# Layer-norm and graph attention: six of eight row groups split before the transpose, and transposed by the DMA engines

### Which function is being tuned?

```
h  = max(layernorm(x), 0)                  # 4096 x 512
# layer 0
node_att = softmax(h @ node_w, over rows)
g  = h @ edge_w                            # 512 x 512 weight
e  = where(adj > 0, g @ g.T, -9e15)
support  = h @ weight                      # 512 x 512 weight
x  = x + (adj * node_att * softmax(e)) @ support + bias
# layer 1
x  = x + relu(adj @ max(layernorm(x), 0) @ weight1)
```

### Which lines change?

Groups 0 and 1 stay as they were. For groups 2 to 7 the relu and the split are made on the normalised rows as they lie, in a new area (h_hl) of four tiles with hi and lo: ScalarE makes hi and VectorE lo, one tile at each of the four products for g of the group before, where they split a bank before. SyncE then issues one DMA transpose for each tile (128 rows of 1,024 16-bit elements, hi and lo together) straight into hT. TensorE's transposes of these groups are gone; it waits ahead of the first product of a group for its four DMA transposes. The loops of all four engines are written out.

```diff
+        h_hl = shared[:, 4096:8192].rearrange("p (t h n) -> p t h n", t=GT, h=2)
 SyncE
-            with sp.Fori(0, (GROUPS - 2) // 2) as s:
...
+            def load_xg(g):
+                sp.wait_ge(h_made, (g - 1) * GT)
+                sp.dma_start(xg[:, g % 2], x_groups[g]).then_inc(xg_in[g % 2], 16)
+
+            def transpose_hg(g, slot):
+                for t in range(GT):
+                    sp.wait_ge(h_lo_made, (g - SPLIT_FROM) * GT + t + 1)
+                    if t == 0:
+                        sp.wait_ge(s_done, (g - 1) * GT)
+                    if t == 0 and slot == 2:
+                        sp.wait_ge(logits_made, (GROUPS - 1) * GT)
+                    sp.dma_start_transpose(hT[slot][:, :, :, t * P:(t + 1) * P].rearrange("p h k n -> p (h k) n"),
+                                           h_hl[:, t].rearrange("p h n -> p (h n)")).then_inc(hT_in[g % 2], 16)
+
+            for g in range(SPLIT_FROM, GROUPS):
+                load_xg(g)
+                if g >= SPLIT_FROM + 2:
+                    transpose_hg(g - 2, g % 2)
...
+            transpose_hg(GROUPS - 2, 0)
             sp.wait_ge(h_made, TILES)
             load_adj(0)
             load_adj(1)
             load_x(0)
-            sp.wait_ge(hT_done, GROUPS * KD)
+            transpose_hg(GROUPS - 1, 2)
 ScalarE
+            def h_hi_of(g, t):
+                act.wait_ge(h_made, g * GT + GT)
+                if t == 0 and g > SPLIT_FROM:
+                    act.wait_ge(hT_in[(g - 1) % 2], (g - SPLIT_FROM + 1) // 2 * GT * 16)
+                nc.scalar.activation(h_hl[:, t, 0], hg[g % 2][:, t], ACT.Relu).then_inc(h_hi_made, 1)
...
-                        hT_hi(g + 1, m, ahead)
+                        h_hi_of(g + 1, m)
 VectorE
+            def h_lo_of(g, t):
+                dve.wait_ge(h_hi_made, (g - SPLIT_FROM) * GT + t + 1)
+                nc.vector.scalar_tensor_tensor(out=h_hl[:, t, 1], in0=hg[g % 2][:, t], scalar=0.0, in1=h_hl[:, t, 0],
+                                               op0=ALU.max, op1=ALU.subtract).then_inc(h_lo_made, 1)
...
-                        hT_lo(g + 1, m, ahead)
+                        h_lo_of(g + 1, m)
 TensorE
-                    if ahead is not None and not first:
-                        transpose_h(g + 1, m, ahead)
-                    if m == 0:
+                    if m == 0 and g < SPLIT_FROM:
                         pe.wait_ge(hT_lo_made, g * KD + KD)
+                    if m == 0 and g >= SPLIT_FROM:
+                        pe.wait_ge(hT_in[g % 2], g // 2 * GT * 16)
...
-            with pe.Fori(0, (GROUPS - 4) // 2) as s:
-                project(s * 2 + 1, 1, 0)
-                project(s * 2 + 2, 0, 1)
-            project(GROUPS - 3, 1, 0)
-            project(GROUPS - 2, 0, 1)
-            project(GROUPS - 1, 2, None, supports=False)
+            for g in range(GROUPS - 1):
+                project(g, g % 2)
+            project(GROUPS - 1, 2, supports=False)
```

More of the change, by code:

```diff
@@ L15 @@
 GT = 4
+SPLIT_FROM = 2
 GROUPS = TILES // GT
@@ L293, in build_program @@
         hT_lo_made = sem("hT_lo_made")
+        h_hi_made = sem("h_hi_made")
+        h_lo_made = sem("h_lo_made")
+        hT_in = [sem("hT_in0"), sem("hT_in1")]
         g_done = sem("g_done")
@@ L609, in hT_hi @@
                 act.wait_ge(hT_done, g * KD + k + 1)
-                if slot == 2 and k == 0:
-                    act.wait_ge(logits_made, (GROUPS - 1) * GT)
                 wait_from(act, s_done, (g - 1) * GT)
                 nc.scalar.activation(hT[slot][:, 0, k], hT_ps[k % 2], ACT.Relu).then_inc(hT_hi_made, 1)
+            def h_hi_of(g, t):
[3 more added lines that the diff above has]
+                nc.scalar.activation(h_hl[:, t, 0], hg[g % 2][:, t], ACT.Relu).then_inc(h_hi_made, 1)
             def s_hi_of(j, t):
@@ L620, in project @@
             def project(g, ahead, supports=True):
-                first = isinstance(g, int) and g == 0
+                first = g == 0
                 for m in range(KD):
                     if ahead is not None and not first:
-                        hT_hi(g + 1, m, ahead)
+                        h_hi_of(g + 1, m)
                     act.wait_ge(g_done, g * KD + m + 1)
@@ L638, in _ @@
             hi_of_weight(w1_hl[:, 0].rearrange("p k n -> p (k n)"), stage_w1, w1_in)
-            with act.Fori(0, (GROUPS - 4) // 2) as s:
-                project(s * 2 + 1, 0)
-                project(s * 2 + 2, 1)
+            for g in range(1, GROUPS - 3):
+                project(g, 1 - g % 2)
             project(GROUPS - 3, 0)
@@ L906, in project @@
                             add_logits(0, 0, t)
-                    if isinstance(g, int) and g >= GROUPS - 2:
+                    if g >= GROUPS - 2:
                         if g == GROUPS - 2:
@@ L913, in project @@
                     dve.wait_ge(xg_in[slot], x_count)
-                    dve.wait_ge(hT_done, g * KD + KD)
+                    if g < SPLIT_FROM:
+                        dve.wait_ge(hT_done, g * KD + KD)
+                    else:
+                        dve.wait_ge(h_lo_made, (g - SPLIT_FROM + 1) * GT)
                     gather_stats(g + 2, slot)
@@ L921, in project @@
                     s_lo_of(g * GT + t, t)
-                    if isinstance(g, int) and g == GROUPS - 3:
+                    if g == GROUPS - 3:
                         add_logits(g + 1, 1 - slot, t)
@@ L948, in _ @@
                   w1_hl[:, 0].rearrange("p k n -> p (k n)"), w_lo_made)
-            with dve.Fori(0, (GROUPS - 4) // 2) as s:
-                project(s * 2 + 1, 1, 0, s * 16 + 32)
-                project(s * 2 + 2, 0, 1, s * 16 + 48)
+            for g in range(1, GROUPS - 3):
+                project(g, g % 2, 1 - g % 2, (g // 2 + 2) * 16)
             project(GROUPS - 3, 1, 0, GROUPS // 2 * 16)
@@ L1215, in support, with project @@
                 product(s_ps[t % 2], lambda a, k: hT[slot][:, a, k, rows], lambda b, k: w_hl[:, b, k, :], s_done)
-            def project(g, slot, ahead, supports=True):
-                first = isinstance(g, int) and g == 0
+            def project(g, slot, supports=True):
+                first = g == 0
                 for m in range(KD):
-                    if ahead is not None and not first:
-                        transpose_h(g + 1, m, ahead)
-                    if m == 0:
+                    if m == 0 and g < SPLIT_FROM:
                         pe.wait_ge(hT_lo_made, g * KD + KD)
+                    if m == 0 and g >= SPLIT_FROM:
+                        pe.wait_ge(hT_in[g % 2], g // 2 * GT * 16)
                     wait_from(pe, g_lo_made, g * KD + m - 1)
@@ L1238, in _ @@
             pe.wait_ge(w_lo_made, 1)
-            project(0, 0, 1)
-            with pe.Fori(0, (GROUPS - 4) // 2) as s:
-                project(s * 2 + 1, 1, 0)
-                project(s * 2 + 2, 0, 1)
-            project(GROUPS - 3, 1, 0)
-            project(GROUPS - 2, 0, 1)
-            project(GROUPS - 1, 2, None, supports=False)
+            for g in range(GROUPS - 1):
+                project(g, g % 2)
+            project(GROUPS - 1, 2, supports=False)
             def make_scores(i, c):
```

### Where does the old version spend its time?

How to read it: one execution, slowest core, us unless ns; L and a number is a source line. 1 busy time by engine, 2 the same in 40 slices (tenths; PEclk the granted TensorE clock), 3 DMA queues, 4 the chain that set the end, 5 groups by cost and what they waited for, 6 DMA issues and landing times.

```text
span 1824.2 us, 23829 instructions
## 1 busy us (share of the span) xinstructions
PE 1784.8 (98%) x8618; PEld 854.4 (47%) x8618; DVE 985.2 (54%) x2103; ACT 720.2 (39%) x1130; POOL 68.2 (4%) x80
## 2 busy tenths in 40 slices
PE   6999989999999999999999999999999999999998
PEld 3444544444544554444444444444444444444444
DVE  7766366556666666766666767676752333331000
ACT  3322364444544455445645545453531322220000
POOL 0000000000000000000000000000000000000000
PEclk9999999999999999999999999999999999999999
DMA  5112177777878878998898998999989999999300
GB/s 181 41 44 75 57 182 181 201 186 191 196 186 201 213 189 198 225 223 214 192 228 202 224 239 192 237 220 255 220 193 249 300 317 310 308 304 254 89 17 23
DMA packets 570874, 353.76 MB, mean 194 GB/s; under 512 B 445328, under 2 KB 509584, under 8 KB 558480
## 3 DMA queue, kind: packets, MB, share of 16 engines
q1 hardware_dynamic: 570768, 352.40, 76.8%
HBM read 161.22 MB, written 82.05 MB: 133 GB/s over the span
## 4 chain that ended last, share of the span: by engine, by line
PE 82%; DMA 5%; DVE 4%; ACT 3%; issue 3%; SPq 2%; POOL 0%; DVEq 0%; ACTq 0%; POOLq 0%
PE banks L1280 28%; PE banks L1197 27%; PE banks L1328 24%; PE banks L1203 3%; DMA probs<-scores_scratch 1%; ACT probs L659 1%; SPq L424 1%; DVE shared L834 1%; DMA arena<-shared 1%; DMA scores_scratch<-scoresT_sb 1%; DVE probs L998 1%; ACT shared L699 1%; DMA arena<-scoresT_sb 1%; DMA x_sb<-in_x 0%; DVE stats L854 0%
## 5 line engine op out<-in xcount | busy, mean ns | idle before, releaser
L1280 PE MATMUL banks<-s_hi,arena 128*128 128x512 f16 x2048 | 625.2, 380 | 0.0
L1280 PE MATMUL banks<-s_lo,arena 128*128 128x512 f16 x1024 | 389.2, 380 | 0.0
L1280 PEld LDWEIGHTS banks<-s_hi,arena 128*128 128x128 f16 x2048 | 201.0, 98 | 237.8 <-issue 2.9
L1197 PE MATMUL banks<-gT_lo,gT_hi 128*128 128x512 f16 (+1 forms) x576 | 209.7, 366 | 0.0
L1197 PE MATMUL banks<-gT_hi,gT_lo 128*128 128x512 f16 (+1 forms) x576 | 209.7, 366 | 0.0
L1197 PE MATMUL banks<-gT_hi 128*128 128x512 f16 (+1 forms) x576 | 209.4, 366 | 0.2 <-DVE chunk_max L998 0.2
L834 DVE SCALAR_TENSOR_TENSOR shared<-probs,shared 128x512 f16<-128x512 f32 x236 | 163.1, 696 | 83.8 <-ACT shared L699 83.7
L699 ACT ACTIVATE shared<-probs 128x512 f16<-128x512 f32 x236 | 147.9, 628 | 134.4 <-DMA arena<-shared 117.9
L1007 DVE TENSOR_TENSOR probs<-probs,arena 128x512 f32<-128x512 f32 x256 | 175.5, 686 | 42.4 <-ACT probs L659 42.0
L1328 PE MATMUL banks<-gT_hi,arena 128*128 128x512 f16 x512 | 194.0, 379 | 0.0
L1328 PE MATMUL banks<-gT_lo,arena 128*128 128x512 f16 x512 | 194.0, 379 | 0.0
(11 more groups left out here) (98 smaller groups left out, 1701.1 us busy)
## 6 DMA issues: line engine op xcount, KB each, us to landing
arena<-in_adj SPq DMA_DIRECT2D x64, 1024.0 KB, 6.3
s_lo<-in_adj SPq DMA_DIRECT2D x32, 1024.0 KB, 9.7
scores_scratch<-scoresT_sb SPq DMA_DIRECT2D x112, 256.0 KB, 2.7
probs<-scores_scratch SPq DMA_DIRECT2D x112, 256.0 KB, 3.7
adj_scratch<-shared SPq DMA_DIRECT2D x64, 256.0 KB, 5.6
adj_scratch<-shared SPq DMA_DIRECT2D x32, 512.0 KB, 5.6
arena<-in_x SPq DMA_DIRECT2D x8, 1024.0 KB, 5.3
x_sb<-in_x SPq DMA_DIRECT2D x32, 256.0 KB, 3.6
```

The lines of the kernel that those rows point to most:

```text
L1197: last = nc.tensor.matmul(bank, stationary(a, k), moving(b, k), start=(k == 0 and n == 0), stop=(k == KD - 1 and n == 2))
L1280: last = nc.tensor.matmul(att_ps[i % 2], pT[:, c, h, b, :], s[:, j, :], start=(j == 0 and m == 0), stop=(j == TILES - 1 and m == 2))
```

### What were the times without the change?

| | before |
|---|---|
| median of three runs | 1823.85 us |
| the profiled execution | 1825.88 us, span 1824.2 us |
| TensorE busy (PE), whole span | 1784.8 us, 98% |
| VectorE (DVE), ScalarE (ACT) busy | 985.2 us, 720.2 us |
| 90 to 120 us of the span: PE, DVE, ACT busy | 29.71, 18.89, 9.72 us |
| 120 to 150 us: PE, DVE, ACT busy | 29.71, 20.70, 8.73 us |
| share of the DMA engines busy in these two stretches | 0.23, 0.00 |
| granted TensorE clock in both | 1.00 of full speed |

### What happened to the run time?

Change in run time: -0.61%.

The changed kernel takes 1812.74 us (median of four runs, 1808.41 to 1814.66) against 1823.82 us (median of four, 1821.39 to 1826.04): a ratio of 0.9939, with a 95% interval from 0.9922 to 0.9956, so 11.1 us faster (8.0 to 14.2 us).

What follows compares the result with a forecast made beforehand. TensorE was taken to bound the stage (busy 29.71 of 30 us); shedding 24 blocks at 0.43 us gains 10.3 us, with nothing from the loops and no late arrival, giving 1813.5 us, range 1809 to 1819 us.

Steps and rivals of the forecast that it cites:

- The price of a block: TensorE, first stage: four transposes cost 0.43 us, though shown as 0.60; 24 blocks in six groups make 10.3 us.
- The arrival of hT: DMA transposes, first stage: last tile lands at 14 to 15 us of a 21.1 us group, 6 us to spare.
- The rival: Transposes sharing the loads' queue: 6 us each, 3 us late in six groups, 18 us waits, 1831 us; slower: chance 0.05.
- The loops: First stage: no idle time of TensorE seen at the loops' ends, so writing them out should give nothing.
- the wait of 0.29 us: TensorE's wait for the supports' lo half, first stage: hangs on VectorE's statistics and should stay, 0.29 us.
- The later stages: After the first stage: they begin earlier by the same time, and their loads move with them.

### Why was the prediction right?

The prediction was 1813.5 us; 1812.74 us was measured. The main cause is that TensorE bounded the first stage and was rid of 24 blocks of four 32-bit transposes. The stage ends 10.52 us earlier (first matmul of the scores at 180.72 us, 191.24 before), and the kernel is 11.1 us faster.

- **The price of a block.** The prediction took 0.43 us, from the distance of two blocks (3.02 us) less 12 matmuls (2.60 us), and not the 0.60 us that a row shows for a block, part of which overlaps the matmuls behind it. 24 blocks made 10.3 us. This held: group 5, which no loop had contained, went from 22.59 to 20.84 us, 0.44 us for each of its four blocks. With the same 24 blocks put back on TensorE as work that nobody reads, and hT still coming by DMA, the distance was 3.03 us again, the scores began at 190.16 us and the kernel took 1827.7 us (the kernel before 1824.8 us). ScalarE's and VectorE's other way of splitting is therefore worth nothing by itself.
- **The arrival of hT.** The prediction had the last tile at 14 to 15 us of a group of 21.1 us, with 6 us to spare. It lands at about 13.7 us of 20.85 us (121.6 less 107.94), with 7 us to spare; TensorE never waits for it. The rival, four transposes that need 6 us each, fell: with every transpose issued twice the kernel took 1813.92 us and TensorE still waited for none. The slack does end: issued twice and all held until the last split, the transposes came 2.65 us late at each of six groups, the scores began at 198.70 us and the kernel took 1825.73 us in a single run.
- **The loops and the wait of 0.29 us: here two steps were wrong, and small.** The prediction read no idle time at the loops' ends, gave their writing-out nothing, and expected VectorE's statistics to keep TensorE's wait for the supports' lo half. But the wait stood in the looped groups 1 to 4 only; group 5, outside the loop, had none. With the loops alone written out the four waits vanished and the four groups became 1.4 us shorter in all. In the loop ScalarE and VectorE, with addresses that follow its count, each started 0.1 us later at a hand-over; that the address is the reason is likely, but not shown by itself.
- **What kept the sum right all the same, in part luck.** Two small things went the other way. Without its transposes TensorE reaches group 1's products sooner than VectorE is ready: two new waits of 0.33 us. And the products of group 0 took 12.34 us (19.83 to 32.17) against 11.81 us before, for which the change gives no reason: with the blocks put back they took 11.86 us. So 24 blocks (10.5 us) and the loops (1.4 us) less 0.66 us and 0.53 us make 10.7 us, where 10.52 us was measured.
- **The later stages: right on the whole, but not step by step.** The prediction had them begin earlier by the same time. From row 3 to row 19 of the long stage, every row lasts equally long to 0.1 us before and after. But the lead there is 14.1 to 14.2 us and not 10.5; at row 31 it is 9.6 us, and at the start of layer 1 it is 11.2 us. Other kernels differ more. With the transposes issued twice and held, the scores began 7.5 us later than before, row 31 0.1 us earlier. With the loops alone written out the scores began 1.9 us earlier, and the time was no shorter (1827.06 against 1824.8 us). So the 10.5 us of the first stage are shown, while the match of the whole time with them to within 1 us is partly luck: the later rows move the end by several us in either direction.

The Trainium skill, "VectorE: DVE Perf Modes", section "Rules for kernel authors", says of a 128x128 transpose to use TensorE if a PSUM destination is acceptable, and the DMA crossbar otherwise. Here PSUM was acceptable, and the measured time decides against that rule: TensorE was busy for 29.71 of 30 us and the DMA engines for less than a quarter, and the move made the kernel 11.1 us faster. The same page, section "The three transpose paths", gives 1309 ns for a 128x128 block of bf16 by DMA against 390 ns by TensorE. Neither is the price in this trace: one DMA transpose of eight such blocks of 16-bit elements takes 1.23 us to issue and 3.1 us to land, off the path, and a 32-bit transpose costs TensorE's stream 0.11 us (0.43 us for four).

### What carries over to other kernels?

Price work on the bounding engine by the distance between repeats with and without it, not by the duration that a row shows; then moving it to an idle engine shortens that stage by just that, as long as the data arrive in time. The arrival is worked out from the last producer's end, the issue time of each transfer in its queue and one landing time. Transfers issued close behind one another can come at a wider distance than one alone (1.38 instead of 1.23 us here). Look for a wait that repeats in looped passes and is missing in the same pass outside the loop: it may come from the loop and not from the engine that the wait names. A gain of one or two microseconds in a first stage need not be seen at the end, where later rows vary by more.

### What did the runs show that was not expected?

The long stage is steady only in its middle. The starts of VectorE's row maximum (rows counted from 0), and the marks around them, in us:

| kernel (its profiled execution) | scores begin | row 1 | row 2 | row 19 | row 31 | layer 1 begins |
|---|---|---|---|---|---|---|
| before | 191.24 | 257.6 | 302.3 | 965.9 | 1333.8 | 1374.8 |
| after | 180.72 | 248.0 | 287.8 | 951.8 | 1324.2 | 1363.6 |
| loops alone | 189.32 | 256.8 | 299.0 | 963.4 | 1332.5 | 1373.0 |
| blocks put back | 190.16 | 257.4 | 299.8 | 964.7 | 1335.8 | 1376.8 |
| issued twice | 179.97 | 246.6 | 292.2 | 955.6 | 1322.4 | 1361.8 |
| issued twice, held | 198.70 | 266.1 | 306.5 | 969.9 | 1333.7 | 1374.6 |

The last kernel begins its scores 7.5 us later than the kernel before. At row 19 it is 4.0 us behind, and at row 31 and at the start of layer 1 0.1 to 0.2 us ahead. So a delay of the first stage was taken back here, as a lead was changed elsewhere.

From row 1 to row 2 it is 44.7 us before, 39.8 us after and 45.6 us with the transposes issued twice. Row 19 comes 14.1 us earlier after than before, more than the first stage gave, and 2.9 us of it is lost again by the start of layer 1. The difference at row 2 begins with one wait of TensorE for ScalarE's copy of the scores, and with the clock behind it. Before:

```profile
262.40 0.38 PE L1280 MATMUL banks<-s_hi,arena 128*128 128x512 f16 x1
266.43 1.11 PE L1203 MATMUL banks<-ident,shared 128*128 128x128 f32 x4 [3.65 <-ACT shared L667]
267.34 0.63 PE L1280 MATMUL banks<-s_hi,arena 128*128 128x512 f16 x1
267.77 0.63 PE L1280 MATMUL banks<-s_lo,arena 128*128 128x512 f16 x1
```

After:

```profile
254.72 0.66 PE L1233 MATMUL banks<-ident,shared 128*128 128x128 f32 x4 [1.41 <-ACT shared L690]
255.22 0.38 PE L1306 MATMUL banks<-s_hi,arena 128*128 128x512 f16 x1
255.43 0.38 PE L1306 MATMUL banks<-s_lo,arena 128*128 128x512 f16 x1
```

Behind the wait of 3.65 us a matmul comes every 0.43 us instead of every 0.21 us, for some 5 us; the granted clock of the stretch from 260 to 270 us is 0.76. That is the lower of TensorE's two levels, 1.2 instead of 2.4 GHz. Behind the wait of 1.41 us the clock stays full. The length of the wait alone does not decide: an earlier one of 2.42 us was followed by the lower level in the changed kernel (granted clock 0.83 from 220 to 230 us) and by the full one in the kernel before (1.00 from 230 to 240 us).

Why the kernel with the blocks put back and the one with the loops alone written out end 2 to 3 us behind the kernel before, although their first stages are 1.1 and 1.9 us shorter, stays open. Row 2 does not explain it (42.5 and 42.3 us, shorter than before); rows 20 to 31, where the DMA engines are busy for 0.97 of the time, differ by several us from kernel to kernel, each profiled once; what makes the difference there is not known.
